# A four-layer convolution kernel on eight cores: earlier lines for the scans, an earlier first unit, and a shorter last sum

## What was changed

Before the last stage, the second mix loads four groups of lines instead of three. The other twelve groups are loaded as halves at the steps m of the first pass with m % 5 equal to 0 or 2, instead of at every second step; the last half group is issued at step 57. In the first stage, the turn and the pyramid of unit 0 stand ahead of the row transforms of unit 1 on TensorE, the table for the pyramid is loaded one transfer earlier, two spare matmuls run ahead of the first unit, and VectorE takes the corner of unit 6 between two sums of unit 7. One spare matmul is added in the corner stage. At the end, the last two tiles get mean and x in one VectorE instruction each, instead of one of ScalarE and two of GpSimd.

```diff
--- before.py
+++ after.py
@@ -128,10 +128,11 @@
         self.minus = self.ctx.enter_context(self.nc.sbuf_tensor("minus", [P, P], F32))
         self.alpha_in, self.minus_done = self.sem("alpha_in", True), self.sem("minus_done", True)
 
-    def keep_busy(self, n):
-
+    def keep_busy(self, n, cols=None):
+
+        lo, hi = cols or COL["EH"]
         for _ in range(n):
-            self.nc.tensor.matmul(self.ps[:, 6], self.t("ID"), self.t("EH"), start=True, stop=True)
+            self.nc.tensor.matmul(self.ps[:, 6], self.t("ID"), self.tab[:, lo:hi], start=True, stop=True)
 
     @staticmethod
     def wait(eng, sem, value):
@@ -168,7 +169,7 @@
 
 
     NX = 4
-    EARLY = 3
+    EARLY = 4
     VT = 2 * B * C
     FRONT = NT // 2 * VT
     CF = 2 * M * C
@@ -470,8 +471,8 @@
                                      ).then_inc(first_in[u] if u < SPLIT and hb == 0 else loaded[u % RING], 16)
                         if (u, hb) == (0, 0):
                             sp.dma_start(pg.tab[:, 0:first], consts[:, 0:first]).then_inc(pg.tab_in, 16)
-                    if u == 1:
-                        sp.dma_start(pg.tab[:, first:second], consts[:, first:second]).then_inc(pg.down_in, 16)
+                        if (u, hb) == (1, 0):
+                            sp.dma_start(pg.tab[:, first:second], consts[:, first:second]).then_inc(pg.down_in, 16)
                 sp.dma_start(pg.tab[:, second:], consts[:, second:]).then_inc(pg.consts_in, 16)
                 for iq in range(MQ):
 
@@ -514,17 +515,19 @@
 
                 pe.wait_ge(pg.tab_in, 16)
                 pe.wait_ge(ones_set, 1)
+                pg.keep_busy(2, (0, COL["ID"][1]))
                 for u in range(NU):
                     s, k = divmod(u, KU)
+                    if u == 1:
+                        fw.pe_turn(pe, 0)
+                        pyramid(0)
                     if u < SPLIT:
                         pe.wait_ge(first_in[u], 16)
                     pe.wait_ge(loaded[u % RING], landed(u))
                     fw.pe_rows(pe, u, lambda hb: R[:, u, hb])
-                    if u > 0:
+                    if u > 1:
                         fw.pe_turn(pe, u - 1)
-                    if u > 1:
                         fw.pe_unit_modes(pe, u - 2)
-                    if u > 0:
                         pyramid(u - 1)
                     if k == 1 and s > 0:
                         fw.pe_sums(pe, s - 1)
@@ -575,7 +578,7 @@
                     return nc.vector.scalar_tensor_tensor(a[:, :, 1:Q1 + 1], xr[:, :, 0:W:2], 2.0, a[:, :, 1:Q1 + 1],
                                                           ALU.mult, ALU.add)
 
-                def lines_of(u):
+                def lines_of(u, between=None):
 
                     xr = R[:, u].rearrange("p n c w -> p (n c) w")
                     a, b = f1[u % 2], f2[u % 2]
@@ -595,6 +598,8 @@
                     nc.vector.scalar_tensor_tensor(b[:, :, 1:Q2 + 1], a[:, :, 1:Q1:2], 2.0, b[:, :, 1:Q2 + 1],
                                                    ALU.mult, ALU.add).then_inc(f2_done, 1)
                     dve.wait_ge(f2_done, u + 1)
+                    if between:
+                        between(u - 1)
                     pg.wait(dve, down_done, 2 * u)
                     nc.vector.tensor_tensor(f3[:, :, :], b[:, :, 0:Q2 - 1:2], b[:, :, 2:Q2 + 1:2], ALU.add).then_inc(odds, 1)
                     summed[0] += 1
@@ -615,8 +620,11 @@
                 for u in range(NU):
                     if u >= SPLIT:
                         dve.wait_ge(loaded[u % RING], landed(u))
-                    lines_of(u)
-                    if u > 0:
+                    if u == NU - 1:
+                        lines_of(u, less_corner)
+                    else:
+                        lines_of(u)
+                    if 0 < u < NU - 1:
                         less_corner(u - 1)
                     if u > KU and u % KU == 1:
                         fw.dve_sums(dve, u // KU - 1)
@@ -1287,6 +1295,7 @@
                     fw.pe_rows(pe, u, lambda hb: dl[u % 2][:, :, :])
 
                 columns(0)
+                pg.keep_busy(1)
                 fields(0)
                 columns(1)
                 for u in range(NU):
@@ -1593,11 +1602,11 @@
         carried, rows = pg.sem("s_carried"), pg.sem("s_rows")
         lined, scans_done = pg.sem("s_lined"), pg.sem("s_scans_done")
         clamped, mixed, z_done = pg.sem("s_clamped"), pg.sem("s_mixed"), pg.sem("s_z_done")
-        raised, summed = pg.sem("s_raised"), pg.sem("s_summed")
+        raised, summed, last_summed = pg.sem("s_raised"), pg.sem("s_summed"), pg.sem("s_last_summed")
         turned, gates_turned = pg.sem("s_turned"), pg.sem("s_gates_turned")
         stored = [pg.sem(f"s_stored{i}") for i in range(NZ)]
         part_in = [pg.sem(f"s_part_in{i}") for i in range(NPT)]
-        KEPT = 3
+        KEPT, LAST = 3, 2
 
         def dx_of(i, phase):
             return dx[i][:, :, phase:phase + W]
@@ -1627,7 +1636,10 @@
                         sp.dma_start(second[HALVES[1 - half]], zi[HALVES[half], 1, :]).then_inc(stored[m % NZ], 16)
 
                 def store_out(m):
-                    sp.wait_ge(summed, 2 * (m - NT + 1))
+                    if m < STEPS - LAST:
+                        sp.wait_ge(summed, 2 * (m - NT + 1))
+                    else:
+                        sp.wait_ge(last_summed, m - (STEPS - LAST) + 1)
                     sp.dma_start(rows_of(out, tile_of(m)), z[m % NZ].rearrange("p r w -> p (r w)")
                                  ).then_inc(stored[m % NZ], 16)
 
@@ -1640,8 +1652,11 @@
 
                 def load_half(m):
 
-                    g, r = m // XG + lines.EARLY, m % XG // RF
-                    if m % RF == 0 and g < NT // XG:
+                    if m % 5 not in (0, 2):
+                        return
+                    half = 2 * (m // 5) + (m % 5 == 2)
+                    g, r = half // RF + lines.EARLY, half % RF
+                    if g < NT // XG:
                         if g >= NT // XG - 2:
                             sp.wait_ge(y_done, NT // 2)
                         pg.wait(sp, lines.x_in[g % lines.NX], 96 * (g // lines.NX))
@@ -1743,6 +1758,11 @@
                     if ahead < STEPS:
                         for r in range(RF):
                             clamping(ahead, r)
+                for m in range(STEPS - LAST, STEPS):
+                    dve.wait_ge(z_done, m + 1)
+                    zi = z[m % NZ].rearrange("p r w -> p (r w)")
+                    nc.vector.scalar_tensor_tensor(zi, zi, sts[:, 0:1], xs[tile_of(m)].rearrange("p r w -> p (r w)"),
+                                                   ALU.add, ALU.subtract).then_inc(last_summed, 1)
 
             @block.gpsimd
             def _(pool):
@@ -1770,9 +1790,6 @@
                         next_row(m, a)
                         if m >= NT + 2:
                             sums(m - 2, a)
-                for m in range(STEPS - 2, STEPS):
-                    for r in range(RF):
-                        sums(m, r)
 
             @block.tensor
             def _(pe):
@@ -1911,10 +1928,9 @@
                     clamp(m)
                     if m + LEAD < NT:
                         x_copy(m + LEAD)
-                    if m > NT:
+                    if NT < m <= STEPS - LAST:
                         raise_mean(m - 1)
                     take(m)
-                raise_mean(STEPS - 1)
 
 
 def build(nc, ins, out):
```

## What the kernel has to compute

```python
x = x + _L0_conv_ref(_gn(x), L0_conv_coeff_real, L0_conv_coeff_imag, L0_conv_proj)   # lowest 32x32 Fourier modes mixed over channels
x = x + _L1_conv_ref(_gn(x))                                                         # wavelet pyramid, 3 levels, in the top left corner
x = x + _L2_conv_ref(_gn(x), L2_conv_coeff_real, L2_conv_coeff_imag, L2_conv_proj)   # as the first layer
x = x + _L3_conv_ref(_gn(x), L3_conv_weights, L3_conv_conv_w, L3_conv_conv_b)        # four clamped scans, then a 1x1 convolution

# the scan of the last layer, in each of four directions
def step(prev, xs):
    xr, wr = xs
    new = jnp.maximum(wr * prev + xr, 0.0)
    return (new, new)
# what follows the scans
ctx = jnp.concatenate([lc, rc, uc, dc], axis=1)
out = jnp.einsum('bkhw,ck->bchw', ctx, conv_w) + conv_b[None, :, None, None]
return jnp.maximum(out, 0.0)
```

## Where the time went without the edit

| | |
|---|---|
| time, median of 3 runs | 651.3 us (649.78 to 656.81) |
| the profiled execution | 653.8 us |
| its span, slowest core (core 0) | 651.8 us |
| spans of the eight cores | 640.8 to 651.8 us |
| busy of the span: TensorE, VectorE, ScalarE, GpSimd | 86%, 86%, 64%, 45% |
| images<-in_x, 256 KB, issue to landing | 4.3 us (median of 28) |
| start of the last stage's steps on core 0 | near 257 us |
| VectorE busy from 255 to 345 us, and from 457 to 640 us | 90.00 of 90 us, 180.48 of 183 us |

### Profiler output for the unedited kernel

The page is one execution under the profiler, slowest core; times in us unless marked ns, Lnnn a source line. Parts: engine busy times, 40 slices in busy tenths (PEclk is TensorE's granted clock), DMA queues, the critical chain, the costliest instruction groups (busy, mean ns, idle before and its releaser), DMA issues.

```text
span 651.8 us, 18908 instructions; the slowest of 8 cores (640.8 to 651.8 us)
## 1 busy us (share of the span) xinstructions
PE 559.1 (86%) x7498; PEld 295.9 (45%) x7498; DVE 559.2 (86%) x1089; ACT 416.5 (64%) x795; POOL 290.4 (45%) x409
## 2 busy tenths in 40 slices
PE   1799988779977777999999989697899898988894
PEld 0277755544443555545454544353433333433342
DVE  3689995766787458999999999599999999999992
ACT  0477853544665356555555555253798989888896
POOL 0001012000002002544444444243799999999997
PEclk9799997999997999999999999799899999999998
DMA  8999961119923391566666665743355555655563
GB/s 235 261 296 281 330 241 66 69 41 310 331 77 85 83 194 44 154 167 160 174 160 184 171 167 152 193 119 106 112 182 179 179 183 175 187 173 185 173 191 116
DMA packets 97560, 112.19 MB, mean 172 GB/s; under 512 B 8896, under 2 KB 76224, under 8 KB 97344
## 3 DMA queue, kind: packets, MB, share of 16 engines
q1 hardware_dynamic: 97472, 110.99, 59.1%
HBM read 71.50 MB, written 38.54 MB: 169 GB/s over the span
## 4 chain that ended last, share of the span: by engine, by line
PE 26%; ACT 17%; issue 6%; SPq 6%; DMA 3%; DVE 2%; POOL 0%; ACTq 0%; POOLq 0%; DVEq 0%
PE ps L1825 16%; ACT modes L1889 7%; ACT s_cu L1875 6%; PE ps L1811 4%; PE ps L1817 3%; SPq L1627 3%; ACT tab L1889 2%; PE ps L1791 2%; SPq L205 2%; PE ps L1799 2%; DMA s_part<-modes 1%; SPq L1625 1%; DVE s_ncx L1713 1%; ACT modes L1887 1%; DMA s_part<-tab 1%
## 5 line engine op out<-in xcount | busy, mean ns | idle before, releaser
L1759 POOL TENSOR_TENSOR s_u<-low,images 128x256 f32<-128x256 f32 x224 | 163.6, 730 | 102.5 <-DVE low L1701 97.0
L1713 DVE TENSOR_TENSOR_SCAN s_ncx<-ps,images 128x512 f32<-128x512 f32 x112 | 135.8, 1213 | 0.1
L1723 DVE TENSOR_TENSOR_SCAN s_dx<-ps,s_ncx 128x255 f32<-128x255 f32 x192 | 120.7, 668 | 0.1
L1701 DVE SCALAR_TENSOR_TENSOR low<-s_u,ps 128x256 f32<-128x256 f32 x253 | 99.6, 394 | 12.7 <-PE ps L1791 8.6
L1875 ACT ACTIVATE s_cu<-s_u 128x512 f32<-128x512 f32 x127 | 80.1, 631 | 37.2 <-POOL s_u L1759 35.5
L1825 PE MATMUL ps<-s_cu,conv_w 64*64 64x256 f32 x1024 | 83.7, 397 | 19.1 <-ACT s_cu L1875 19.1
L1825 PE MATMUL ps<-s_ncx,conv_w 64*64 64x256 f32 x1024 | 79.8, 382 | 8.6 <-ACT tab L1885 4.3
L1765 POOL TENSOR_TENSOR modes<-modes,images 128x256 f32<-128x256 f32 x84 | 61.5, 732 | 3.7 <-ACT modes L1901 1.5
L1825 PE MATMUL ps<-s_dx,conv_w 64*64 64x256 f32 x768 | 59.7, 381 | 0.0
L1825 PEld LDWEIGHTS ps<-s_cu,conv_w 64*64 64x64 f32 x1024 | 30.2, 133 | 62.2 <-ACT s_cu L1875 57.7
L1885 ACT COPY modes<-ps 128x512 f32<-128x512 f32 x48 | 28.2, 587 | 38.2 <-PE ps L1825 20.4
(11 more groups left out here) (250 smaller groups left out, 1058.2 us busy)
## 6 DMA issues: line engine op xcount, KB each, us to landing
images<-in_x SPq DMA_DIRECT2D x16, 1024.0 KB, 14.1
images<-s_part SPq DMA_DIRECT2D x61, 256.0 KB, 2.9
out<-modes SPq DMA_DIRECT2D x48, 256.0 KB, 2.1
images<-in_L_real SPq DMA_DIRECT2D x16, 512.0 KB, 12.4
images<-in_L_imag SPq DMA_DIRECT2D x16, 512.0 KB, 15.7
images<-in_x SPq DMA_DIRECT2D x28, 256.0 KB, 4.3
s_part<-modes SPq DMA_DIRECT2D x46, 128.0 KB, 3.2
s_part<-modes SPq DMA_DIRECT2D x92, 64.0 KB, 3.0
```

The source lines that it names most:

```text
L1701: op = nc.vector.scalar_tensor_tensor(carry[at % 2][:, :], prev, 0.0, g, ALU.max, ALU.mult)
L1713: nc.vector.tensor_tensor_scan(line(m, ncx[i][:].rearrange("p r w -> p (r w)")), line(m, pg.ps[:, H_GATES[m % 2]]), line(m, xs[tile_of(m)] ...
L1723: op = nc.vector.tensor_tensor_scan(line(m, dx[i][:, r, 1:W]), line(m, pg.ps[:, H_GATES[m % 2], r * W:(r + 1) * W][:, body]), line(m, ncx[ ...
L1759: op = nc.gpsimd.tensor_tensor(u[i][:, r, :], carry[at % 2][:, :], x, ALU.subtract)
```

## On the chip

The kernel now needs 2.3% more time.

The changed kernel took 667.68 us (median of 6 runs, 665.49 to 669.14); the kernel before, timed beside it, took 651.64 us. The ratio is 1.0228, 95% interval 1.0185 to 1.0272: slower by 2.3%.

A forecast was written before the change was run, and what follows sets the result against it. The prediction took VectorE to set the pace of the first stage and of the scans' first pass. Its terms, -5 + 5 - 1.4 + 0.5, came to about -1 us: 650 us, between 640 and 658.

The forecast's parts named there:

- The first stage: First stage, where VectorE waited 5.88 us for TensorE: unit 0's pyramid going first saves about 5 us on core 0.
- The end: End of the kernel: ScalarE's 0.72 and GpSimd's 1.41 us become one VectorE pass of 0.77 us, -1.4 us.
- The fewer issues up to step 48: Scans, first pass: 12 issues saved by step 48, 7.8 us, so nearly all waiting for late stores, 8 us, goes.
- The late halves: Scans, first pass: last half groups come too late and stall TensorE, about +13 us together, VectorE absorbing perhaps one.
- group 15: Scans, step 57: half issued after step 56's result and three stores, wanted at once by TensorE, a stall near 8 us.
- group 14: Scans, first pass: one step more than at step 57, but six gate loads (3.9 us) go ahead, a stall near 6 us.
- the strongest way to the other side: Scans: halves stall TensorE longer, its clock falls, the front's gain is lost, 660 us; slower by over 1% had chance 0.20.
- The fourth early group: Second mix: six more issues go ahead of its statistics store, perhaps +0.5 us.

## Looking back

### Why the prediction was wrong

The prediction gave 650 us, no change within 1%, with a range of 640 to 658; the time was 667.68 us. The main cause is that the new spacing issues the last half groups of lines too late. TensorE's transforms that open groups 13, 14 and 15 stood 4.93, 5.97 and 7.91 us for them on the slowest core, and VectorE, which sets the pace of these steps, stood 24.7 us for TensorE where it had stood 6.7. With only the last six halves issued one to three steps earlier the kernel took 649.68 us.

Point by point:

- The first stage was to gain about 5 us from unit 0's pyramid going first. In the mean of the eight cores the second mix's loads began 5.9 us earlier, with a scatter from 0.2 us later to 9.9 us earlier. With this part and the shorter end but the old loading of lines the kernel took 643.82 and 645.14 us, ratio 0.9914, which is 5.6 us faster; less 1.4 us for the end, 4.2 us are left for the first stage. This step was right.
- The end was to gain 1.4 us from one VectorE pass in place of three. It did: 1.4 us.
- The fewer issues up to step 48 were to end the waits for late stores, 8 us. TensorE's waits for the copies behind those stores did go, from 8.5 to 0.4 us on core 0, and with four early groups and a half at every second step they were back, 7.8 us on core 5. The 8 us were not won all the same. With the last six halves issued earlier VectorE still stood 6.4 us for TensorE in the mean of the cores, against 7.3 us before, as a wait for a late half group had come in where the waits for stores had been.
- The late halves were foreseen, and this is the step that was sized wrongly. The prediction had a stall near 8 us for group 15 and near 6 us for group 14, less 1 us that VectorE absorbs, 13 us in all. It left out group 13, whose second half goes at step 47 for a transform of step 49: it took 5.51 us to land, and TensorE stood 4.93 us. It also priced the waits at the clock of a busy TensorE. From 405 to 410 and from 425 to 430 us the granted clock was 0.50 of full, 1.2 GHz, and from 447 to 452 us 0.61. The transform and mix behind the first two long waits took 4.5 us (1.13 + 0.85 + 2.56) where 2.3 us (0.59 + 0.43 + 1.29) is usual: 2.2 us more, twice, and 2.0 us after the third wait. The three stalls are 18.8 us and the slow steps 6.4 us, 25.2 us in all, of which VectorE absorbed 2.0: it stood 23.2 us in these three waits instead of 13. The prediction named the lower clock only as the strongest way to the other side, with 660 us.
- The two stalls that it did price came out near in size, group 15 for the right reason and group 14 by luck. For group 15 it counted the stores and loads issued behind the result of step 56 and the landing, and that is what the trace shows (3.4 and 4.3 us, 7.91 us of wait). For group 14 it let six gate loads delay the halves. In the trace these loads were issued by 404.3 us, during the stall of group 13 that the prediction did not have, and the queue stood idle for 2.0 us before the halves of group 14 were due. The 5.97 us are, with rounding, the 8.6 us from the result of step 51 to the landing, less the 2.7 us by which this result came before TensorE was ready.
- The fourth early group was to cost 0.5 us. This step failed by the larger factor: from the first load of lines to the scaling of the weights it cost 5.4 us on core 0 and 6.0 us on core 5. In every kernel run with four early groups TensorE stood 2.0 to 4.1 us in the last matmuls ahead of the scans, on all eight cores, and in both kernels with three it did not on any. On core 0 another 1.9 us went between SyncE's loads of the statistics and the scaling of the weights (6.2 us against 4.3 us), where the first matmuls of the scans ran at half the clock, 1.13 us instead of 0.66.

So the sum was -5 + 5 - 1.4 + 0.5. On the slowest core of the changed kernel, core 5, it was -5.4 + 18.0 - 1.4 + 6.0 = +17.2 us, where the 18.0 are 23.2 us of new waits less 5.2 us of old ones. The lines part alone in the kernel before took 670.02 and 671.35 us, ratio 1.0317, which with 0.9914 for the rest makes the measured 1.0228.

The granted clock of 0.50 stands right behind the waits of 4.93 and 5.97 us, in which TensorE did nothing. The Trainium skill, TensorE: Matmul & The Clock Gate, section What's actually happening, says the same: the low clock is the default, and only activity lifts it. The trace agrees for these stalls, and each of them was paid for a second time by the slow step behind it.

What stays open is why TensorE stood in the second mix. The profile's view of waits names nothing. On core 0 the fourth group's transfers kept the DMA engines busy at 0.9 or more until about 243 us, and the stand lasted from 241.97 to 244.69 us. One DMA packet points to the program itself. The trace has a queue that it calls instruction, with packets of 16 KB; from 233 to 248 us on core 0, after, it moved one:

```profile
q8 instruction: 1, 0.02, 0.6%
```

It moved from 241.73 to 243.14 us, and the one before it had ended at 232.48 us. On all 32 cores that show a stand (eight cores, four kernels) TensorE went on 1.2 to 1.6 us after the end of such a packet. The place is fixed too: the stand is behind the 234th of the 256 matmuls on every core of three of these kernels, and behind the 240th in the fourth, whose program is another. So it is likely that TensorE's program came late behind the loads, but that the packet is TensorE's is inferred from its time, and no run isolated it.

### What to carry to other kernels

When loads are spread over a loop, write for each one the step at which it is issued and the step at which it is needed, the last ones above all: a half per 2.5 steps against a need of one per 2 eats a fixed lead of 4 groups until nothing is left at step 57. A wait that one issuing queue causes can move instead of going away: fewer issues per step took TensorE's waits for late stores from 8.5 to 0.4 us on core 0, but the lead that this used up was missing at the end, and even with the last six halves issued earlier VectorE's waits only fell from 7.3 to 6.4 us in the mean. Price a stall of TensorE with the slow steps that follow it, and look at what an earlier burst of loads meets in the stage that it is moved into. Here the half of step 57 was issued and waited for in the same step, and TensorE stood 7.91 us for it. The Trainium skill, DMA: Bandwidth & Descriptors, section Rules for kernel authors, says to issue a transfer early and to wait for it late, and the trace agrees.

### What the runs showed of the hardware

With a burst of four groups of loads (24 transfers of 128 or 256 KB, issued back to back) TensorE stood 2.0 to 4.1 us in a stream of small matmuls that waited for no data, on all eight cores of four kernels; with 18 transfers there was no stand on any core of two kernels. Each stand ended 1.2 to 1.6 us after a 16 KB packet of the queue named instruction.

The median landing of a 256 KB half line was 5.0 us in the changed kernel and 4.3 us in the kernel before, but 4.2 us with only the last six halves moved and 4.3 us with the lines part alone, on the slowest core of each profiled execution. So the 5.0 us do not belong to the number or the spacing of the transfers.

From 405 to 410 us and from 425 to 430 us, behind waits of 4.93 and 5.97 us, TensorE's granted clock was 0.50; after the 0.47 us wait its eight matmuls took the full-speed 0.66 us.
